# The second layer's first expert group: its routing spread over the last four attention iterations, and skipped steps that wait for no slot

**Profile.** The page is one execution under the profiler, slowest core; times in us unless marked ns, Lnnn a source line. Parts: engine busy times, 40 slices in busy tenths (PEclk is TensorE's granted clock), DMA queues, the critical chain, the costliest instruction groups (busy, mean ns, idle before and its releaser), DMA issues. The chain is left out here.

```text
span 1646.1 us, 47952 instructions
## 1 busy us (share of the span) xinstructions
PE 1489.6 (90%) x15296; PEld 1083.0 (66%) x15297; DVE 1203.6 (73%) x2929; ACT 886.5 (54%) x1911; POOL 748.9 (45%) x956
## 2 busy tenths in 40 slices
PE   2999999999999983799579999999959999999997
PEld 1788788778878863799558778777734444444443
DVE  5788888888888873574158888887847668776673
ACT  1676776677676652455336666666524443444432
POOL 4134434433443444122377777777504344344443
PEclk9999999999999987899889999999979999999999
DMA  8600000000000034566300000000000000000000
GB/s 211 186 15 13 18 14 13 16 16 13 13 19 13 13 97 136 148 187 194 97 27 23 22 26 23 22 26 21 13 1 1 7 7 0 6 6 6 6 7 7
DMA packets 83526, 69.36 MB, mean 42 GB/s; under 512 B 17122, under 2 KB 72786, under 8 KB 83346
## 3 DMA queue, kind: packets, MB, share of 16 engines
q1 hardware_dynamic: 65794, 36.54, 8.1%
q0 software_dynamic: 12416, 30.17, 5.9%
q10 hardware_dynamic: 5264, 2.01, 0.4%
HBM read 41.41 MB, written 27.26 MB: 42 GB/s over the span
## 5 line engine op out<-in xcount | busy, mean ns | idle before, releaser
L1832 POOL TENSOR_TENSOR d_h<-d_a,d_wb 128x512 f32<-128x512 f32 x128 | 163.2, 1275 | 259.4 <-DVE d_a L1693 97.3
L1652 ACT ACTIVATE d_th<-d_g_bank 128x512 f32<-128x512 f32 x136 | 81.2, 597 | 235.6 <-PE d_u_bank L1586 228.9
L1682 DVE SCALAR_TENSOR_TENSOR d_a<-d_th,d_g_bank 128x512 f32<-128x512 f32 x136 | 93.2, 685 | 104.3 <-ACT d_th L1652 101.1
L1441 POOL DMA_INDIRECT c_fetched<-expert_outputs,c_out_rows x128 | 139.7, 1091 | 42.5 <-issue 41.5
L456 POOL DMA_INDIRECT expert_tokens<-r_kept,r_rows x128 | 130.9, 1023 | 53.0 <-issue 45.3
L1585 PE MATMUL d_g_bank<-d_xT,wT 128*128 (+1 forms) x272 | 141.5, 602 | 13.9 <-DVE d_h L1693 10.3
L1605 PE MATMUL d_y_bank<-d_h,wT 128*128 128x512 f32 x272 | 139.2, 592 | 0.8 <-PEq L68 0.5
L1586 PE MATMUL d_u_bank<-d_xT,wT 128*128 (+1 forms) x272 | 139.8, 596 | 0.0
L850 POOL TENSOR_TENSOR a_tmp<-a_mv,eps 128x1 f32<-128x1 f32 x32 | 14.5, 453 | 250.1 <-DVE a_mv L827 243.2
L670 PE MATMUL a_ring<-b_values,a_kvT 128*128 128x512 f32 x256 | 127.4, 607 | 0.8 <-PEq L68 0.6
L698 PE MATMUL a_ring<-a_kvT,b_values 128*128 128x256 f32 x512 | 118.4, 385 | 2.0 <-ACTq L68 1.0
(11 more groups left out here) (256 smaller groups left out, 3777.3 us busy)
## 6 DMA issues: line engine op xcount, KB each, us to landing
b_rows<-expert_tokens SPq DMA_DIRECT2D x192, 64.0 KB, 2.0
expert_outputs<-b_y POOLq DMA_DIRECT2D x48, 256.0 KB, 2.9
b_values<-in_L_ffn_values_dram SPq DMA_DIRECT2D x8, 512.0 KB, 5.8
ctx_sb<-in_ctx_dram SPq DMA_DIRECT2D x4, 512.0 KB, 7.8
x_sb<-in_x_dram SPq DMA_DIRECT2D x4, 512.0 KB, 7.8
expert_tokens<-r_kept,r_rows POOLq DMA_INDIRECT x128
c_fetched<-expert_outputs,c_out_rows POOLq DMA_INDIRECT x128, 2.6
out_dram<-x_sb SPq DMA_DIRECT2D x8, 256.0 KB, 2.3
```

Source lines behind the costliest of these rows:

```text
L1441: pool.indirect_dma_start(fetched[:, j, :], None, g["ys"], bass.IndirectOffsetOnAxis(rows_u[:, j:j + 1], 0), bounds_check=SLOTS0 * P - 1). ...
L1652: ins = act.activation(th[:, b % 2, :], banks["g"][:, b % 2, :], ACT.Tanh, scale=0.5)
L1682: return dve.scalar_tensor_tensor(a[:, b % 2, :], th[:, b % 2, :], 1.0, banks["g"][:, b % 2, :], ALU.add, ALU.mult)
L1832: ins = pool.tensor_tensor(h[:, b % 3, :], a[:, b % 2, :], wb[:, b % 2, :], ALU.mult)
```

**Timings so far.**

| what | value |
|---|---|
| time, median of 3 (lowest to highest) | 1646.28 us (1645.37 to 1648.74) |
| the profiled execution: time, span | 1647.67 us, 1646.1 us |
| TensorE busy over the span | 90% |
| VectorE busy | 73% |
| ScalarE busy | 54% |
| GpSimd busy | 45% |
| TensorE busy in 1158 to 1168 us, 1188 to 1198, 1208 to 1218, 1218 to 1228 (10 us each) | 10.00, 7.42, 6.76, 1.11 us |
| granted TensorE clock in the same stretches | 1.00, 1.00, 0.52, 0.65 |
| store of a group of the result (256 KB), issue to landing | 2.3 us |

**Task.**

```python
x = x + jnp.tanh(g_xattn[1]) * _L1_xattn_ref(_layernorm(x), ctx_1024, ctx_1024, mask, ...)   # 16 heads of 64
x = x + jnp.tanh(g_ffn[1]) * _L1_ffn_ref(_layernorm(x), gate_w, gate_bias, ...)

# in _L1_ffn_ref: 32 experts in 4 groups
scores = jax.nn.sigmoid(jnp.einsum('th,eh->te', x, gate_w))
scores_choice = scores + gate_bias[None, :]
...                      # the best 2 of the 4 groups, by the sum of their top 2
masked = jnp.where(expert_mask > 0, scores_choice, 0.0)
_, topk_idx = jax.lax.top_k(masked, 8)
topk_w = jnp.take_along_axis(scores, topk_idx, axis=1)
topk_w = topk_w / (topk_w.sum(-1, keepdims=True) + 1e-20) * 2.5
...                      # every expert is a gated MLP of width 64; weighted sum, and a shared MLP
```

**Patch.** The first group's early steps are cut into three parts for TensorE, ScalarE and VectorE and put between named steps of iterations 30 to 33. VectorE: statistics ahead of step `stats` of iteration 30, normalisation ahead of `q0` of iteration 30, top-8 ahead of `norm` of iteration 32. TensorE: turn ahead of `pt0` of iteration 31, a wait for ScalarE's copies ahead of `s` of iteration 31 (the turn uses the bank of the scores), logits ahead of `pt0` of iteration 32, the weights' turn behind everything. On GpSimd the variance's root and the building of the selection matrix (`make_select`) change their order and go behind all iterations. In the attention a skipped step of TensorE no longer waits for a slot of the ring. In the experts a run of skipped steps becomes one wait and one increment (`skip_run`).

```diff
+    def skip_run(self, eng, names, i, it, runs):
+        if i > 0 and not runs(names[i - 1], it):
+            return
+        end = i
+        while end < len(names) and not runs(names[end], it):
+            end += 1
+        if self.at(names[i], it) > 1:
+            eng.wait_ge(self.sem, self.at(names[i], it) - 1)
+        eng.sem_inc(self.sem, end - i)
...
-                        if n == "pv1" and runs(n, it):
+                        if isinstance(it, int) and (it, n) in between:
+                            between[it, n]()
+                        if not runs(n, it):
+                            PE.skip(pe, n, it)
                             continue
-                        for r in (n, "pv1") if n == "pv0" and runs(n, it) else (n,) if n in RING else ():
+                        if n == "pv1":
+                            continue
+                        for r in (n, "pv1") if n == "pv0" else (n,) if n in RING else ():
                             i = RING.index(r) - RSLOTS
                             src = VE if RING[i][0] == "q" else SC
                             pe.wait_ge(src.sem, src.at(RING[i], it if i >= 0 else it - 1))
...
                 def first_rows():
+                    pe.wait_ge(VE.sem, VE.at("add1", TILES - 2))
+                    e1.on_tensor(pe, -1, e1.tensor_parts[0])
+
+                def first_bank_free():
+                    pe.wait_ge(e1.SC.sem, e1.SC.at("x", -1))
+
+                def first_logits():
                     pe.wait_ge(VE.sem, VE.at("add1", TILES - 1))
-                    e1.on_tensor(pe, -1, e1.tensor_parts[0])
+                    e1.on_tensor(pe, -1, e1.tensor_parts[1])
 
                 def first_weights():
                     pe.wait_ge(e1.selected, 2)
-                    e1.on_tensor(pe, -1, e1.tensor_parts[1])
-                over_tiles(nc.tensor, body, {TILES: first_rows, TILES + 1: first_weights})
+                    e1.on_tensor(pe, -1, e1.tensor_parts[2])
+                between = {(TILES - 1, "pt0"): first_rows, (TILES - 1, "s"): first_bank_free,
+                           (TILES, "pt0"): first_logits}
+                over_tiles(nc.tensor, body)
+                first_weights()
...
-                over_tiles(nc.scalar, body, {TILES: lambda: e1.on_scalar(act, -1, e1.scalar_parts[0]),
-                                             TILES + 1: lambda: e1.on_scalar(act, -1, e1.scalar_parts[1])})
+                between = {(TILES - 1, "pt0"): lambda: e1.on_scalar(act, -1, e1.scalar_parts[0]),
+                           (TILES, "pt0"): lambda: e1.on_scalar(act, -1, e1.scalar_parts[1])}
+                over_tiles(nc.scalar, body)
+                e1.on_scalar(act, -1, e1.scalar_parts[2])
...
+                between = {(TILES - 2, "stats"): lambda: e1.on_vector(dve, -1, e1.vector_parts[0]),
+                           (TILES - 2, "q0"): lambda: e1.on_vector(dve, -1, e1.vector_parts[1]),
+                           (TILES, "norm"): lambda: e1.on_vector(dve, -1, e1.vector_parts[2])}
                 with nc.allow_low_precision("the three parts of a weight add up to it exactly"):
-                    over_tiles(nc.vector, body, {TILES - 1: lambda: e1.on_vector(dve, -1, e1.vector_parts[0]),
-                                                 TILES: lambda: e1.on_vector(dve, -1, e1.vector_parts[1])})
+                    over_tiles(nc.vector, body)
...
-                def first_rstd():
-                    e1.make_select(pool)
-                    e1.on_gpsimd(pool, -1)
-                over_tiles(nc.gpsimd, body, {TILES - 1: first_rstd})
+                over_tiles(nc.gpsimd, body)
+                e1.on_gpsimd(pool, -1)
+                e1.make_select(pool)
...
-            for n in names:
+            for i, n in enumerate(names):
                 if not runs(n, it):
-                    PE.skip(pe, n, it)
+                    PE.skip_run(pe, names, i, it, runs)
                     continue
...
+        self.tensor_parts = parts(PE.names, "x", "logits")
+        self.scalar_parts = parts(SC.names, "x", "logits")
+        self.vector_parts = parts(VE.names, "aggr", "norm")
```

More of the change, by code:

```diff
@@ L1201, in fetches, with over_tiles @@
             return not isinstance(tile, int) or 0 <= tile < TILES
-        def over_tiles(eng, body, behind=None):
+        def over_tiles(eng, body):
             for it in range(-2, 2):
@@ L1210, in over_tiles @@
                 body(it)
-                if it in behind:
-                    behind[it]()
         with nc.Block() as block:
@@ L1293, in body @@
                             pe.wait_ge(src.sem, src.at(RING[i], it if i >= 0 else it - 1))
-                        if not runs(n, it):
-                            PE.skip(pe, n, it)
-                        elif n == "pv0":
+                        if n == "pv0":
                             pv()
@@ L1643, in on_scalar @@
         def on_scalar(act, it, names=SC.names):
-            for n in names:
+            for i, n in enumerate(names):
                 if not runs(n, it):
-                    SC.skip(act, n, it)
+                    SC.skip_run(act, names, i, it, runs)
                     continue
@@ L1801, in step @@
                 return dve.tensor_copy(w3[:, :, 2, :], wrest[:, :, :])
-            for n in names:
+            for i, n in enumerate(names):
                 if not runs(n, it):
-                    VE.skip(dve, n, it)
+                    VE.skip_run(dve, names, i, it, runs)
                 elif n[:2] == "go":
@@ L1811, in on_gpsimd @@
         def on_gpsimd(pool, it, names=PO.names):
-            for n in names:
+            for i, n in enumerate(names):
                 if not runs(n, it):
-                    PO.skip(pool, n, it)
+                    PO.skip_run(pool, names, i, it, runs)
                     continue
@@ L1849, in __init__, with parts @@
         self.VE = VE
[L1850 to L1855, removed]
+        self.SC = SC
+        def parts(names, *cuts):
+            at = [0] + [names.index(c) + 1 for c in cuts] + [len(names)]
+            return [names[x:y] for x, y in zip(at, at[1:])]
+        self.tensor_parts = parts(PE.names, "x", "logits")
+        self.scalar_parts = parts(SC.names, "x", "logits")
+        self.vector_parts = parts(VE.names, "aggr", "norm")
 def experts1(nc, m0, g, out, e1):
```

**Effect.** Change in run time: -0.54%.

The changed kernel takes 1637.13 us (median of 8 runs, 1635.69 to 1640.91) beside 1645.82 us of the kernel before (8 runs). The ratio is 0.9946, 95% interval 0.9934 to 0.9958: by the ratio 8.9 us less, between 6.9 and 10.9. The profiled execution's span is 1636.2 us instead of 1646.1.

What follows compares the result with a forecast made beforehand. VectorE was taken to set the seam's end, waiting for the router's logits, and its skips to fill the span's end. Seam 8 us plus tail 3 us gave 11 us off 1646.3: 1635.3 us, range 1630.5 to 1640.5.

Steps and rivals of the forecast that it cites:

- the seam between attention and experts: Second attention to second expert stage: VectorE sets the end; router starts once tile 29 is written; 8 us gained.
- the end: Behind VectorE's last update: skips merged into one leave the store of 2.3 us and the closing; 3 us less.
- some fifty skips behind VectorE's last update: End of the span: 51 skips of about 0.13 us fill the distance from update at 1639.72 to 1646.1.
- The single skip: VectorE at the seam, between weight parts and last tile's update: eighteen skipped steps of 0.137 us each.
- I charge 3 in all: Iterations 30 and 31: inserted statistics, normalisation, ScalarE's copies and the moved matrix build together cost 3 us.
- GpSimd's build of the selection matrix would move and stretch other instructions: GpSimd beside VectorE: the build moves about ten microseconds later, stretching other instructions instead of a normalisation (1.94 us).
- a little of 10.24: Routing on VectorE at the seam: merged skips save a little of 10.24 us, leaving 9.8 us.
- 16.1 us of routing, skips and two updates: Seam after tile 29's update: 9.8 us routing, then 6.3 us for twice 18 skips and an update.

Runs made afterwards that it cites:

- the first group's turn moved: Changed kernel with the first group's turn directly ahead of iteration 31's scores and the two copies behind ScalarE's copies of the probabilities: 1636.99 us, ratio 0.9938.
- the build first: Changed kernel with GpSimd building the selection matrix ahead of the first group's root, as before the change: 1634.19 us, ratio 0.9922.

**Why the prediction held in its sum and missed in its parts.**

The forecast was 1635.3 us, in a range of 1630.5 to 1640.5; measured were 1637.13. It had put 8 us on the seam between attention and experts, through the new order of the first group's steps, and 3 us on the end, through merged skips. The seam gave 4.0 us and the end 3.5. That the sum came near is partly luck: merged skips at the seam, which the forecast counted at almost nothing there, made up for a new order that as placed gained little.

**The main cause.** What made the kernel faster is the merging of skipped steps. Alone, in the old order, it took the stretch from the scores' addition of attention iteration 29 to the end of the span from 478.15 to 469.93 us, 8.2 us; the whole change took it to 470.84. The new order alone gained 2.1 us there, and 0.17% of the time by the runs (0.04 to 0.30%). Together they gain 7.3, less than the merging alone: as placed, the new order adds nothing that can be seen. These stretches come from one execution each, and 0.9 us of the changed kernel's 470.84 is a clock that came back later behind the seam. With the first group's turn moved the same stretch behind the seam took 6.60 us instead of 7.37, so it is no fixed price of the order.

**The end: right, and a little small.** Forecast was that some fifty skips behind VectorE's last update fill the distance to the end of the span. From the start of that update to the end it went from 7.13 to 3.62 us, 3.5 instead of 3, and stays 7.07 us long in the new order with every skip single. Another 0.66 us came ahead of that update, where the forecast had nothing; merging on TensorE alone gives all of it. The single skip was put at 0.137 us from 18 skips in a gap of 2.48 us. There are 22, since the routing itself ends with four, so one costs 0.113 us; 18 in 2.04 us and 19 in 2.15 us in the changed kernel say the same. 51 of them are 5.8 us, and the span of before ended 6.4 us behind the update. That VectorE's skips alone fill it is not shown: merging TensorE's alone left the end at 7.12 us, but TensorE's 41 skips behind its last turn (the transposition of the result), at an estimated 0.16 us each from the 2.8 us that merging nineteen into one saved at the seam, would end at about the same time as VectorE's 51. Only merging on all engines moved the end.

**The seam: the step that failed is "I charge 3 in all" for the work put into iterations 30 and 31.** The update of tile 29 ended 31.84 us after the addition of iteration 29 before, and 40.20 after: 8.4 us later. The forecast had seen that GpSimd's build of the selection matrix would move and stretch other instructions, and priced it as if it would cost the same in the new place. It costs more, because in the new place the instructions under it stand ahead of everything that iteration 31 needs. Between the additions of iterations 30 and 31 the trace finds 10.4 us more: 1.4 us for the statistics, 3.1 for the stretched scaling of the probabilities (4.44 us instead of 1.29), 2.7 for the stretched normalisation, 3.0 on TensorE between query scaling and scores, since turn, probabilities and values had all waited and then ran largely at the lower clock. Between the additions of 29 and 30, where the build lay before, 2.1 us came back. With GpSimd made to wait for VectorE's last update of x in iteration 30 before it builds the matrix, the two additions were 13.50 instead of 20.66 us apart and the update of tile 29 ended at 34.0 us: 2.2 us later than before instead of 8.4. So the charge of 3 us fits the inserted steps (13.50 us beside 10.28 before), and the higher price of the build in its new place is what it left out; with the build moved, the stretch to the end is 463.62 us, 6.3 us better than the merging alone. By the times that advantage is less certain: 0.9909 (0.9887 to 0.9931) of before beside 0.9932 (0.9912 to 0.9952).

The Trainium skill, "SBUF — State Buffer", section "Who interferes with whom", says that VectorE and GpSimd share a pair of ports as an exclusive lock and that whichever issues first holds it for its whole instruction. By that section a VectorE instruction with two inputs in SBUF contends with a GpSimd one that reads SBUF, a `tensor_scalar` can contend in a mode that takes both ports, and a reduction on trn2 never does. The traces agree: with the build first, two updates of x and a normalisation ended in step with its three copies (2.01, 1.89, 1.94 us instead of about 0.3), and the reduction to the maximum kept its 1.28 us under the build in the kernel with the build behind the updates.

**The share of the merging at the seam: not seen.** The forecast gave merged skips only "a little of 10.24", the routing's time on VectorE (0.80 us measured). In the kernel before, though, TensorE's pause ahead of the turn (the transposition of the first group's normalised rows) was for the most part nineteen single skips in its queue behind the attention's work:

```profile
1209.16 1.08 PE L1622 MATMUL c_scores<-ident,d_xf 128*128 128x128 f32 x4 [3.95 <-PEq L68]
```

Merged on TensorE alone the pause is 1.15 us instead of 3.95 and the seam 3.4 us shorter. Both remedies go for the same pause, the new order by leaving it behind and the merging by shortening it, so their gains at the seam do not add. The start of the routing fits this: in the old order the merging brought it from 45.73 to 42.74 us after the addition of iteration 29, in the new order only from 40.96 to 40.12.

**From the update of tile 29 on: right in kind, and a little large.** Forecast 16.1 us of routing, skips and two updates; measured 14.9 us (1205.56 to 1220.45).

The skipped attention steps that no longer wait for a slot were not tried alone. In the changed kernel's trace the last output projection starts 0.9 us behind ScalarE's copy of its input (1212.18 to 1213.05), and the end of the seam is VectorE's.

**What to carry to other kernels.**

Count the bookkeeping that an engine does between its busy rows: a wait and an increment per skipped step cost 0.11 us each on VectorE here, and runs of them stood in the two places where everything waited, in TensorE's queue at the seam and at the end of the span. When work is moved to an earlier place, ask what the engine beside it will then be doing: the same matrix build on GpSimd cost 7.2 us more under the scaling and normalisation than a few microseconds later. And when two parts of a change aim at one pause, run each part alone before giving either the gain.

**What was not expected of the hardware.**

Two VectorE instructions that elsewhere take 1.29 us together took 4.44 us under three GpSimd copies. Four of a normalisation took 6.11 us instead of 1.12 when they fell under the build alone, which fits instructions that pass one by one, each behind a whole copy of 1.9 us. The build itself grew less, from 5.74 to 6.47 us. After TensorE had paused for 6.67 us its granted clock was 0.58 over the next 6 us; after a pause of 1.85 us, with the build behind the updates, it stayed at 1.00. Behind the pause at the end of the seam the gate matmuls of the second expert block took 1.81 us in the changed kernel, and 1.10 before the change; that is most of the 0.89 us that the first three blocks gave back.
